# Feed-forward stage: routing weights repeated over partitions through DRAM, shared chunks first, SiLU in one activation

## The chip, the core and the metric

The program runs on 1 core of one Trainium2 chip. The metric is the device time of one launch in microseconds (us); lower is better. The kernel before takes 3927.09 us, the median of 3 runs (3926.58 to 3931.44).

## What is computed

One transformer layer on x of shape 16 x 1024 x 256 in float32: attention (16 heads of 16), a residual and a layer norm, then a feed-forward stage, a residual and a layer norm. Only the feed-forward stage is touched. Cut to it:

```python
sg = xf @ shared_gate_w.T; su = xf @ shared_up_w.T          # 512 shared hidden units
shared_out = silu(sg) * su @ shared_down_w.T
topk_idx, w, _ = _route(xf, router_w, correction_bias)      # sigmoid scores, 2 of 4 groups, 4 of 16 experts
combine = zeros((S, E)).at[arange(S)[:, None], topk_idx].add(w)
g = einsum('sc,ech->esh', xf, gate_w); u = einsum('sc,ech->esh', xf, up_w)   # 16 experts x 64 units
h = silu(g) * u
hw = h * combine.T[:, :, None]                              # one weight for each token and expert
routed = einsum('esh,ehc->sc', hw, down_w)
return shared_out + routed
```

Every expert is computed for every token; the routing weight `combine` is zero where an expert was not chosen.

## The kernel before

`attention` runs first and leaves its normalised rows in a DRAM tensor `x1`; `feed_forward` (L813) reads them. The two are separate blocks, one after the other. In `feed_forward` the 16384 tokens are worked in 32 tiles of 512 (`NTB`, `TB`). The 1024 routed and 512 shared hidden units together form 12 chunks of 128 (`CH`): in the kernel before, chunks 0 to 7 are routed (`CR`, two experts each) and 8 to 11 shared (`CS`). Each engine has its own instruction list, the loop `tiles` runs the tiles in order (the first and the last written out, the others two to a loop round), and semaphores counted by `Steps` order the engines among themselves.

What one chunk c does:

- TensorE, `gate_up` (L1290): 6 products into `psG[:, c % 2]`, 6 into `psU[:, c % 2]` (float16 high and low parts, 512 columns each). Before the first it waits for step `u{c-2}` of VectorE, which frees the banks. For a routed chunk comes one more product, L1309: `pick[:, c]`, a 0/1 matrix, times `cT` puts the two experts' weights on 64 partitions each of `psC`. Then `down` (L1311) of chunk c-2: 12 products of 256 columns into `psD`, after VectorE's `low`.
- ScalarE: L1015 `sig` = sigmoid of `psG`, then `high` (L989) of chunk c-1: float16 copy of `hid`.
- VectorE, `chunk` (L1164): step `g`, L1166: `sig` times `psG` (sigmoid becomes SiLU); `low` (L1074) of chunk c-1: the float16 rest; step `u`, L1176: `hid` = `psU` times `sig`; for a routed chunk step `h`, L1181: `hid` times `psC`.

Beside the chunks of tile i run, at fixed places, the front of tile i+1 and the end of tile i-1. Front: TensorE transposes x (L1274, `front_x`) after chunks 3 and 4, ScalarE copies it out, TensorE makes the router's logits (L1281) after chunk 6, ScalarE takes their sigmoid (L986) after chunk 7's `high`, VectorE does the routing (`router_steps`, at chunks 7 to 9) and `combine` (L1148, chunk 10: three bf16 parts of the weights), TensorE transposes those parts (L1287, `front_comb`, at the end of chunk 11), and VectorE copies them to `cT` (L1162, `copy_comb`, after chunk 11). End of tile i-1: the residual (L1186, step `y`, at chunk 1), statistics and normalised output at chunks 2 and 3, each on VectorE.

SyncE's queue issues the transfers, in a fixed order: in `main` of tile i it waits for `y` of tile i-1 and loads `xb` of tile i+1 (L928), then waits for the normalised rows and stores tile i-1 (L942). The first products of `front_x` at chunk 3 need that `xb`. Before the first tile, a setup loads and transposes the weights, finds their largest values (L1042), brings them to a common scale across partitions (L975, GpSimd) and splits them into two float16 parts.

Of the kernel before, what the change touches and what calls it, by code (L numbers as in the profile page):

```python
# [812 lines left out]
def feed_forward(nc, x1, rw, cb, gw, uw, dw, sgw, suw, sdw, out):  # L813
    with ExitStack() as ctx:
        def sb(name, shape, dt=F32):
            return ctx.enter_context(nc.sbuf_tensor(name, shape, dt))
# [4 lines left out]
        def sem(name):  # L821
            return ctx.enter_context(nc.semaphore(name))
# [19 lines left out]
        id32 = sb("id32b", [P, P])  # L842
        idb = sb("idb", [P, P], BF16)
        lower = sb("lower", [P, 4, 4])
        pick = sb("pick", [P, CR, P], BF16)
        xb = sb("xb", [P, 2, SUB, D])
        xT = sb("xTb", [P, 2, 2, TB])
        cT = sb("cT", [P, 2, TB], BF16)
        sig = sb("sig", [P, 2, TB])
# [16 lines left out]
        wsum = sb("wsum", [P, SUB])  # L866
        comb = sb("comb", [P, SUB, P], BF16)
        y = sb("yb", [P, SUB, D])
# [7 lines left out]
        psC, psF = ps("psC", [P, TB]), ps("psF", [P, TB])  # L876
        psFh = psF[:].bitcast(BF16)

# [12 lines left out]
                  *[f"taken{s}" for s in range(SUB)], "esel", "w", "ws", "wr", "rec",  # L891
                  "comb", "c1", "r1", "c2", "r2", "c3", "cT"]
        DV_F = Steps(sem("dve_front"), RSTEPS)
        PE_C = Steps(sem("pe_chunk"), [f"{n}{c}" for c in range(CH) for n in ("gate", "up", "comb")[:3 if c < CR else 2]])
        down_done = sem("down_done")
        sig_done = sem("sig_done")
        high_done, low_done = sem("high_done"), sem("low_done")
        DV_C = Steps(sem("dve_chunk"), [f"{n}{c}" for c in range(CH) for n in ("g", "u", "h")[:3 if c < CR else 2]])
        DV_L = Steps(sem("dve_lnb"), ["y"] + [f"s{i}" for i in range(SUB)] + [f"a{i}" for i in range(SUB)] + [*RSQRT]
# [22 lines left out]
        def last_of(c):  # L922
            return f"h{c}" if c < CR else f"u{c}"

        @block.sync
        def _(sp):
            def load(i, k):
                sp.dma_start(xb[:, k], rows(x1, i)).then_inc(x_loaded[k], 16)  # L928

            def prologue():  # L930
                load(0, 0)
                sp.dma_start(rl[0:E], rw).then_inc(shared_loaded, 16)
                sp.dma_start(cbias[:], cb.partition_broadcast(P)).then_inc(shared_loaded, 16)
                for half in range(2):
                    sp.dma_start(wg[:, half, 0:CR, :].rearrange("p c (e h) -> p (c e) h", e=2),
                                 gw[:, P * half:P * half + P, :].rearrange("e c h -> c e h")).then_inc(loads[0], 16)
                sp.dma_start(wd[:, 0:CR, :], dw.rearrange("(c e) h o -> (e h) c o", e=2)).then_inc(loads[2], 16)
                sp.sem_inc(stored, 16)

            def store(i):  # L940
                DV_L.wait(sp, i, f"n{SUB - 1}")
                sp.dma_start(rows(out, i), y[:]).then_inc(stored, 16)  # L942

            def main(i, k, edge):
                if edge != "last":
                    if edge != "first":
                        DV_L.wait(sp, i - 1, "y")
                    load(i + 1, 1 - k)
                if edge != "first":
                    store(i - 1)  # L950

            def tail():
                store(NTB - 1)
                sp.wait_ge(stored, 16 * (NTB + 1))
            tiles(sp, prologue, main, tail)

        @block.gpsimd
        def _(pool):
# [3 lines left out]
                                         pattern=[[-1, P]], channel_multiplier=1))  # L962
            link(nc.gpsimd.tensor_copy(idb[:], id32[:]))
            link(nc.gpsimd.memset(lower[:], 1.0))
            link(nc.gpsimd.affine_select(out=lower[:], in_=lower[:], compare_op=ALU.is_gt, fill=0.0, base=0,
                                         pattern=[[1, 4], [-1, 4]], channel_multiplier=0))
            link(nc.gpsimd.memset(pick[:], 0.0))
            for part in range(3):
                v = pick[:].rearrange("p c (e h) -> p c e h", e=2)
                link(nc.gpsimd.affine_select(out=v, in_=v, compare_op=ALU.not_equal, fill=1.0, base=-E * part,  # L970
                                             pattern=[[-2, CR], [-1, 2], [0, EH]], channel_multiplier=1))
            link(nc.gpsimd.memset(comb[:], 0.0))
            assert c[0] == FPOOL_SETUP
# [4 lines left out]
        def _(act):  # L978
# [17 lines left out]
            def prologue():  # L996
                for src, dst in ((sgw, sgl), (suw, sul), (sdw, sdl)):
                    act.dma_start(dst[:], src.rearrange("(s p) d -> p s d", p=P)).then_inc(shared_loaded, 16)
                for half in range(2):
                    act.dma_start(wu[:, half, 0:CR, :].rearrange("p c (e h) -> p (c e) h", e=2),  # L1000
                                  uw[:, P * half:P * half + P, :].rearrange("e c h -> c e h")).then_inc(loads[1], 16)
# [6 lines left out]
            def main(i, k, edge):  # L1008
                for c in range(CH):
# [3 lines left out]
                    elif edge != "first":  # L1013
                        DV_C.wait(act, i - 1, f"u{CH - 2 + c}")
                    nc.scalar.activation(sig[:, c % 2, :], psG[:, c % 2, :], ACT.Sigmoid,  # L1015
                                         scale=unscale[:, 0:1]).then_inc(sig_done, 1)
# [9 lines left out]
        def _(dve):  # L1026
            V = nc.vector

            banks = [psG[:, 0], psG[:, 1], psU[:, 0], psU[:, 1], psD[:, 0], psD[:, 1]]
            dsts = [wg[:, 0, CR:], wg[:, 1, CR:], wu[:, 0, CR:], wu[:, 1, CR:], wd[:, CR:, 0:P], wd[:, CR:, P:2 * P]]  # L1030
            for n, (bank, dst) in enumerate(zip(banks, dsts)):
# [116 lines left out]
            def combine(i, k):  # L1148
                c1, c2, c3 = (comb[:, :, E * n:E * n + E] for n in range(3))
                tt(i, "comb", w[:], w[:], wsum[:].unsqueeze(2).to_broadcast([P, SUB, E]), ALU.mult, "rec")  # L1150
                DV_F.wait(dve, i, "comb")
                step(DV_F, V.tensor_copy(c1, w[:]))
                tt(i, "r1", w[:], w[:], c1, ALU.subtract, "c1")
                DV_F.wait(dve, i, "r1")
                step(DV_F, V.tensor_copy(c2, w[:]))
                tt(i, "r2", w[:], w[:], c2, ALU.subtract, "c2")
                DV_F.wait(dve, i, "r2")
                step(DV_F, V.tensor_copy(c3, w[:]))

            def copy_comb(i, k):  # L1160
                PE_F.wait(dve, i, "comb")
                step(DV_F, V.tensor_copy(cT[:, k, :], psFh[:, 0:TB]))  # L1162

            def chunk(i, k, c, edge):  # L1164
                dve.wait_ge(sig_done, i * CH + c + 1)
                step(DV_C, V.scalar_tensor_tensor(out=sig[:, c % 2], in0=psG[:, c % 2], scalar=unscale[:, 0:1],  # L1166
                                                  in1=sig[:, c % 2], op0=ALU.mult, op1=ALU.mult))
                if c:
# [4 lines left out]
                if c >= 2 or edge != "first":  # L1173
                    dve.wait_ge(low_done, i * CH + c - 1)
                DV_C.wait(dve, i, f"g{c}")
                step(DV_C, V.scalar_tensor_tensor(out=hid[:, c % 2], in0=psU[:, c % 2], scalar=unscale[:, 1:2],  # L1176
                                                  in1=sig[:, c % 2], op0=ALU.mult, op1=ALU.mult))
                if c < CR:
                    PE_C.wait(dve, i, f"comb{c}")
                    DV_C.wait(dve, i, f"u{c}")  # L1180
                    step(DV_C, V.tensor_tensor(hid[:, c % 2], hid[:, c % 2], psC[:], ALU.mult))  # L1181

# [32 lines left out]

            def main(i, k, edge):
                steps = router_steps(i + 1, 1 - k)
                for c in range(CH):
                    chunk(i, k, c, edge)
                    if edge != "first":  # L1220
# [23 lines left out]
            def tail():  # L1244
# [3 lines left out]
                norm_out(NTB - 1)  # L1248
            tiles(dve, prologue, main, tail)

        @block.tensor
        def _(pe):
# [15 lines left out]
            def front_x(i, k, a, load):  # L1268
                if a == 0:
                    pe.wait_ge(x_loaded[k], load * 16 + 16)  # L1270
                else:
                    AC_F.wait(pe, i, "h0")
# [11 lines left out]
            def front_comb(i, k):  # L1284
                DV_F.wait(pe, i, "c3")
                for s in range(SUB):
                    mm = pe.transpose(psFh[:, P * s:P * s + P], comb[:, s, :], idb[:])  # L1287
                step(PE_F, mm)

            def gate_up(i, k, c, edge):  # L1290
                for w_, ps_, name in ((wg16, psG, "gate"), (wu16, psU, "up")):
# [9 lines left out]
                    step(PE_C, mm)  # L1301
                if c == 0:
                    DV_F.wait(pe, i, "cT")
                if c < CR:
                    if c:
                        DV_C.wait(pe, i, f"h{c - 1}")
                    elif edge != "first":
                        DV_C.wait(pe, i - 1, f"h{CR - 1}")
                    step(PE_C, pe.matmul(psC[:], pick[:, c, :], cT[:, k, :], start=True, stop=True))  # L1309

# [47 lines left out]

FPOOL_SETUP = 10
MAXIMA = 7 + 3  # L1360
# [27 lines left out]
```

## Time and profile before

The profiled execution took 3930.72 us, of which the span shown in the trace is 3929.0 us; its mean granted TensorE clock was 0.979. Its time is 3.63 us above the median of the runs.

| | attention and gap, 0 to 2226 us | setup of feed-forward, 2226 to 2276 us | 32 tiles and end, 2276 to 3929 us |
|---|---|---|---|
| what it is | not touched | weights, first tile's front and routing | the loop of chunks |

| engine, whole span | busy us | share |
|---|---|---|
| TensorE matmul | 3693.0 | 94% |
| TensorE weight load (beside the matmuls) | 1665.1 | 42% |
| VectorE | 3072.8 | 78% |
| ScalarE | 2501.3 | 64% |
| GpSimd | 686.8 | 17% |

The shares are means over stages that differ: in the feed-forward loop TensorE is busy all the time and ScalarE a third of it. The program was read in the order: page, busy time by stretch, the groups by line and form within the loop, the chain that ended last, the timeline of one tile, then the DMA view. In a timeline, a row gives the start, the duration of the merged instructions, engine, line, operation and tiles; a matmul's own end is modelled, so the distance from one start to the next is the better measure of what TensorE spends.

### The profile page before, as it was taken

Reading aid. Unit: us, or ns where it says so; the run is one execution under the profiler, and the core shown is the slowest. Engines: PE = TensorE matmul, PEld = TensorE weight load, DVE = VectorE, ACT = ScalarE, POOL = GpSimd, SP = SyncE. Lnnn points to the kernel's source line nnn. Section 1 sums busy time; section 2 is a strip of 40 time slices with the busy share of each in tenths; the row PEclk is TensorE's granted clock in tenths of the full one; section 3 lists DMA queues with packets and bytes.
Section 4 is the critical chain, followed back from the end, with each engine's and each line's share of the span. In section 5 each row is a group of like instructions: output and inputs, shape, how many; then the busy total and the mean of one; then the engine's idle time right before and its main releaser. Section 6 shows DMA issues by size and latency. Waiting matters only on the chain. (4 is left out here: it accounts for less than half of the span.)

```text
span 3929.0 us, 85564 instructions
## 1 busy us (share of the span) xinstructions
PE 3693.0 (94%) x28314; PEld 1665.1 (42%) x28314; DVE 3072.8 (78%) x8053; ACT 2501.3 (64%) x3000; POOL 686.8 (17%) x1459
## 2 busy tenths in 40 slices
PE   2799999999999999999999589999999999999998
PEld 1233323233233232333332246666666666666665
DVE  8678778777787787778872478888888888888887
ACT  0799999999999898999999433333333333333332
POOL 4232333233323332333231000000000000000000
PEclk7899999999999999999999789999999999999999
DMA  3333333333333332333330300000000000000000
GB/s 79 68 68 68 68 80 79 69 68 79 80 68 68 79 79 69 68 79 79 68 71 28 81 12 23 17 22 19 19 22 22 22 22 22 22 22 22 16 22 17
DMA packets 498016, 195.05 MB, mean 50 GB/s; under 512 B 412752, under 2 KB 497376, under 8 KB 497632
## 3 DMA queue, kind: packets, MB, share of 16 engines
q1 hardware_dynamic: 490544, 187.49, 20.7%
q10 hardware_dynamic: 7088, 3.02, 0.3%
q8 instruction: 170, 2.79, 0.3%
q14 instruction: 214, 1.75, 0.1%
HBM read 56.25 MB, written 33.55 MB: 23 GB/s over the span
## 5 line engine op out<-in xcount | busy, mean ns | idle before, releaser
L414 ACT ACTIVATE prob<-psS 128x1024 f32<-128x1024 f32 x2048 | 1952.5, 1025 | 233.4 <-PE psS L709 222.3
L721 PE MATMUL psO<-prob,v_stat 128*32 128x512 f32 x8192 | 1095.7, 607 | 3.0 <-POOL v_stat L376 2.0
L1015 ACT ACTIVATE sig<-psG,unscale 128x512 f32<-128x512 f32 x384 | 263.8, 687 | 1105.8 <-PE psG L1299 1034.6
L709 PE MATMUL psS<-qk 64*128 64x512 f16 x4096 | 779.2, 385 | 99.7 <-ACT prob L414 37.7
L709 PEld LDWEIGHTS psS<-qk 64*128 64x128 f16 x4096 | 196.9, 93 | 1128.4 <-ACT prob L414 1053.4
L1299 PE MATMUL psG<-xT,w_f 128*128 128x512 f16 x2304 | 561.1, 380 | 17.9 <-DVE w_f L1066 17.9
L1319 PE MATMUL psD<-w_f,hid 128*128 128x256 f16 x4608 | 565.6, 273 | 0.3 <-DVE hid L1077 0.3
L1299 PE MATMUL psU<-xT,w_f 128*128 128x512 f16 x2304 | 561.2, 380 | 0.0
L1319 PEld LDWEIGHTS psD<-w_f,hid 128*128 128x128 f16 x4608 | 450.8, 98 | 134.1 <-DVE hid L1077 0.6
L1166 DVE SCALAR_TENSOR_TENSOR sig<-psG,unscale,sig 128x512 f32<-128x512 f32 x384 | 286.9, 747 | 213.7 <-ACT sig L1015 202.5
L1299 PEld LDWEIGHTS psU<-xT,w_f 128*128 128x128 f16 x2304 | 225.8, 98 | 272.8 <-issue 1.7
L680 PE MATMUL pr<-wqkv,xT 64*128 64x256 f16 x4416 | 306.5, 273 | 7.4 <-DVE v_all L508 7.4
L1299 PEld LDWEIGHTS psG<-xT,w_f 128*128 128x128 f16 x2304 | 224.6, 99 | 207.2 <-DVE w_f L1066 18.1
L554 DVE STREAM_TRANSPOSE osb<-psO 128x512 f32<-128x512 f32 x128 | 91.7, 716 | 257.8 <-PE psO L721 257.7
L1176 DVE SCALAR_TENSOR_TENSOR hid<-psU,unscale,sig 128x512 f32<-128x512 f32 x384 | 286.1, 745 | 1.1 <-PE psU L1299 1.1
L721 PEld LDWEIGHTS psO<-prob,v_stat 128*32 128x32 f32 x8192 | 161.4, 108 | 288.3 <-issue 264.4
L1077 DVE TENSOR_TENSOR hid<-hid 128x512 f16<-128x512 f32 x384 | 262.0, 682 | 0.8 <-ACT hid L994 0.7
L324 POOL TENSOR_TENSOR x_parts<-x_tile,x_inv 128x512 f16<-128x512 f32 x128 | 142.7, 1135 | 632.6 <-DVE x_un L450 481.0
L680 PEld LDWEIGHTS pr<-wqkv,xT 64*128 64x128 f16 x4416 | 218.3, 95 | 71.6 <-DVE v_all L508 8.7
L994 ACT CAST hid<-hid 128x512 f16<-128x512 f32 x384 | 234.1, 610 | 6.4 <-DVE hid L1176 1.6
L374 POOL TENSOR_TENSOR pspare<-id 128x1 f32<-128x1 f32 x504 | 119.1, 236 | 666.7 <-PE psO L721 613.9
L1181 DVE TENSOR_TENSOR hid<-hid,psC 128x512 f32<-128x512 f32 x256 | 176.1, 688 | 26.6
(185 smaller groups left out, 3392.8 us busy)
## 6 DMA issues: line engine op xcount, KB each, us to landing
x_tile<-in_L_attn_x SPq DMA_DIRECT2D x64, 256.0 KB, 3.3
y<-in_L_attn_x SPq DMA_DIRECT2D x16, 1024.0 KB, 6.7
x<-y SPq DMA_DIRECT2D x16, 1024.0 KB, 4.4
xb<-x SPq DMA_DIRECT2D x32, 512.0 KB, 3.8
out<-yb SPq DMA_DIRECT2D x32, 512.0 KB, 2.9
qk<-parts SPq DMA_TRANSPOSE x128, 4.5
xT<-x_parts SPq DMA_TRANSPOSE x64, 3.8
w_f<-in_L_ffn_gate_w SPq DMA_DIRECT2D x2, 512.0 KB, 14.1
```

The costliest lines, as they stand in the source:

```text
L414: nc.scalar.activation(prob[:, n % 8, :], psS[:, n % 2, :], ACT.Exp, scale=DH ** -0.5 / (QS * QS)).then_inc(exp_done, 1)
L680: mm = pe.matmul(banks[:, e, 0:D], xT[r, buf, xp, tiles[e], c, :], wqkv[r, wp, c, slot, :], start=(c == 0 and xp == wp), stop=(c == 3 and ...
L709: mm = pe.matmul(psS[:, n % 2, 512 * e:512 * e + 512], qk[r, par, 1, pair, P * s:P * s + P], qk[r, par, 0, pair, 512 * h:512 * h + 512], s ...
L721: mm = pe.matmul(psO[32 * j:32 * j + 32, h, :], vstat[:, s, j].rearrange("p a d -> p (a d)"), prob[:, (4 * s + 2 * h + j // 2) % 8, 512 * ...
L994: nc.scalar.copy(hid16[:, c % 4, 0, :], hid[:, c % 2, :]).then_inc(high_done, 1)
L1015: nc.scalar.activation(sig[:, c % 2, :], psG[:, c % 2, :], ACT.Sigmoid, scale=unscale[:, 0:1]).then_inc(sig_done, 1)
L1077: V.tensor_tensor(hid16[:, c % 4, 1, :], hid[:, c % 2, :], hid16[:, c % 4, 0, :], ALU.subtract).then_inc(low_done, 1)
L1166: step(DV_C, V.scalar_tensor_tensor(out=sig[:, c % 2], in0=psG[:, c % 2], scalar=unscale[:, 0:1], in1=sig[:, c % 2], op0=ALU.mult, op1=ALU ...
L1176: step(DV_C, V.scalar_tensor_tensor(out=hid[:, c % 2], in0=psU[:, c % 2], scalar=unscale[:, 1:2], in1=sig[:, c % 2], op0=ALU.mult, op1=ALU ...
L1181: step(DV_C, V.tensor_tensor(hid[:, c % 2], hid[:, c % 2], psC[:], ALU.mult))
L1299: mm = pe.matmul(ps_[:, c % 2, :], w_[:, wp, a, c, :], xT16[:, k, xp, a, :], start=(a == 0 and wp == xp), stop=(a == 1 and wp == 1))
L1319: mm = pe.matmul(psD[:, s // 2, D * (s % 2):D * (s % 2) + D], hid16[:, c % 4, hp, P * s:P * s + P], wd16[:, wp, c, :], start=(c == 0 and s ...
```

## The change

In words:

1. **The product per routed chunk goes.** L1309 and the matrix `pick` are removed, with `idb` and the three bf16 parts. `front_comb` now transposes the float32 weights `w` (16 columns), and `copy_comb` copies 16 rows of 512 float32 to `cT`.
2. **The weights go through DRAM.** A new function `spread_comb` on SyncE's queue waits for `cT`, stores it to a DRAM tensor `comb_rows` (16 rows of 2 KB), waits for that to land, and issues four loads that repeat each row over 64 partitions of a new tile `spread` (float32, 128 x 8 x 512 for each of two buffers). The four loads together fill 2 MB per tile, 512 KB each. It stands behind the store of tile i-1 and ahead of the `xb` load of the next round. Step `h` multiplies by `spread` in SBUF in place of `psC` in PSUM.
3. **The order of the chunks.** Shared chunks are 0 to 3 and routed ones 4 to 11. `h` waits for half the loads at chunk 4 and for the others at chunk 8.
4. **SiLU.** ScalarE computes Silu of `psG` directly; VectorE's step `g` is removed. The router's Sigmoid stays at chunk 7.
5. GpSimd's setup loses `pick`, `idb` and `comb` (6 instructions of 10).

The diff, cut to its core:

```diff
@@ -840,12 +840,11 @@
-        pick = sb("pick", [P, CR, P], BF16)
+        spread = sb("spread", [P, 2, CR, TB])
...
-        cT = sb("cT", [P, 2, TB], BF16)
+        cT = sb("cT", [E, TB])
@@ -864,7 +863,7 @@
-        comb = sb("comb", [P, SUB, P], BF16)
+        comb_rows = nc.dram_tensor("comb_rows", [2, E, TB], F32, kind="Internal")
@@ -889,13 +887,15 @@
-                  "comb", "c1", "r1", "c2", "r2", "c3", "cT"]
+                  "comb", "cT"]
...
-        PE_C = Steps(sem("pe_chunk"), [f"{n}{c}" for c in range(CH) for n in ("gate", "up", "comb")[:3 if c < CR else 2]])
+        comb_stored, comb_spread = sem("comb_stored"), [[sem(f"comb_spread{k}{h}") for h in range(2)] for k in range(2)]
+        spread_passed = sem("spread_passed")
+        PE_C = Steps(sem("pe_chunk"), [f"{n}{c}" for c in range(CH) for n in ("gate", "up")])
...
-        DV_C = Steps(sem("dve_chunk"), [f"{n}{c}" for c in range(CH) for n in ("g", "u", "h")[:3 if c < CR else 2]])
+        DV_C = Steps(sem("dve_chunk"), [f"{n}{c}" for c in range(CH) for n in ("u", "h")[:1 if c < CS else 2]])
@@ -920,7 +920,7 @@
         def last_of(c):
-            return f"h{c}" if c < CR else f"u{c}"
+            return f"u{c}" if c < CS else f"h{c}"
@@ -932,10 +932,27 @@
                 for half in range(2):
-                    sp.dma_start(wg[:, half, 0:CR, :].rearrange("p c (e h) -> p (c e) h", e=2),
+                    sp.dma_start(wg[:, half, CS:CH, :].rearrange("p c (e h) -> p (c e) h", e=2),
                                  gw[:, P * half:P * half + P, :].rearrange("e c h -> c e h")).then_inc(loads[0], 16)
-                sp.dma_start(wd[:, 0:CR, :], dw.rearrange("(c e) h o -> (e h) c o", e=2)).then_inc(loads[2], 16)
+                sp.dma_start(wd[:, CS:CH, :], dw.rearrange("(c e) h o -> (e h) c o", e=2)).then_inc(loads[2], 16)
                 sp.sem_inc(stored, 16)
+                spread_comb(0, 0, "first")
+
+            def spread_comb(i, k, edge):
+                DV_F.wait(sp, i, "cT")
+                sp.sem_inc(spread_passed, 1)
+                sp.dma_start(comb_rows[k], cT[:]).then_inc(comb_stored, 16)
+                sp.wait_ge(comb_stored, 16 * i + 16)
+                sp.sem_inc(spread_passed, 1)
+                if edge == "":
+                    DV_C.wait(sp, i - 2, f"h{CH - 1}")
+                    sp.sem_inc(spread_passed, 1)
+                for early in range(2):
+                    cs = slice(CR // 2 * early, CR // 2 * early + CR // 2)
+                    for e in range(2):
+                        rows_of = comb_rows[k].rearrange("(c e) t -> e c t", e=2)[e][cs]
+                        sp.dma_start(spread[EH * e:EH * e + EH, k, cs],
+                                     rows_of.unsqueeze(0).to_broadcast([EH, CR // 2, TB])).then_inc(comb_spread[k][early], 16)
@@ -948,6 +965,8 @@
                     store(i - 1)
+                if edge != "last":
+                    spread_comb(i + 1, 1 - k, edge)
@@ -960,16 +979,9 @@
-            link(nc.gpsimd.tensor_copy(idb[:], id32[:]))
...
-            link(nc.gpsimd.memset(pick[:], 0.0))
-            for part in range(3):
-                v = pick[:].rearrange("p c (e h) -> p c e h", e=2)
-                link(nc.gpsimd.affine_select(out=v, in_=v, compare_op=ALU.not_equal, fill=1.0, base=-E * part,
-                                             pattern=[[-2, CR], [-1, 2], [0, EH]], channel_multiplier=1))
-            link(nc.gpsimd.memset(comb[:], 0.0))
@@ -1012,7 +1024,7 @@
                         DV_C.wait(act, i - 1, f"u{CH - 2 + c}")
-                    nc.scalar.activation(sig[:, c % 2, :], psG[:, c % 2, :], ACT.Sigmoid,
+                    nc.scalar.activation(sig[:, c % 2, :], psG[:, c % 2, :], ACT.Silu,
                                          scale=unscale[:, 0:1]).then_inc(sig_done, 1)
@@ -1146,25 +1158,15 @@
             def combine(i, k):
-                c1, c2, c3 = (comb[:, :, E * n:E * n + E] for n in range(3))
                 tt(i, "comb", w[:], w[:], wsum[:].unsqueeze(2).to_broadcast([P, SUB, E]), ALU.mult, "rec")
-                DV_F.wait(dve, i, "comb")
-                step(DV_F, V.tensor_copy(c1, w[:]))
-                tt(i, "r1", w[:], w[:], c1, ALU.subtract, "c1")
-                DV_F.wait(dve, i, "r1")
-                step(DV_F, V.tensor_copy(c2, w[:]))
-                tt(i, "r2", w[:], w[:], c2, ALU.subtract, "c2")
-                DV_F.wait(dve, i, "r2")
-                step(DV_F, V.tensor_copy(c3, w[:]))
...
                 PE_F.wait(dve, i, "comb")
-                step(DV_F, V.tensor_copy(cT[:, k, :], psFh[:, 0:TB]))
-
-            def chunk(i, k, c, edge):
-                dve.wait_ge(sig_done, i * CH + c + 1)
-                step(DV_C, V.scalar_tensor_tensor(out=sig[:, c % 2], in0=psG[:, c % 2], scalar=unscale[:, 0:1],
-                                                  in1=sig[:, c % 2], op0=ALU.mult, op1=ALU.mult))
+                if not (isinstance(i, int) and i == 0):
+                    dve.wait_ge(comb_stored, 16 * i)
+                step(DV_F, V.tensor_copy(cT[:], psF[0:E, 0:TB]))
+
+            def chunk(i, k, c, edge, h):
                 if c:
@@ -1172,13 +1174,14 @@
                     dve.wait_ge(low_done, i * CH + c - 1)
-                DV_C.wait(dve, i, f"g{c}")
+                dve.wait_ge(sig_done, i * CH + c + 1)
                 step(DV_C, V.scalar_tensor_tensor(out=hid[:, c % 2], in0=psU[:, c % 2], scalar=unscale[:, 1:2],
                                                   in1=sig[:, c % 2], op0=ALU.mult, op1=ALU.mult))
-                if c < CR:
-                    PE_C.wait(dve, i, f"comb{c}")
+                if c >= CS:
+                    if c in (CS, CS + CR // 2):
+                        dve.wait_ge(comb_spread[k][c > CS], h * 32 + 32)
                     DV_C.wait(dve, i, f"u{c}")
-                    step(DV_C, V.tensor_tensor(hid[:, c % 2], hid[:, c % 2], psC[:], ALU.mult))
+                    step(DV_C, V.tensor_tensor(hid[:, c % 2], hid[:, c % 2], spread[:, k, c - CS], ALU.mult))
@@ -1268,6 +1277,8 @@
                     pe.wait_ge(x_loaded[k], load * 16 + 16)
+                    if not (isinstance(i, int) and i == 0):
+                        DV_F.wait(pe, i - 1, "cT")
                 else:
@@ -1282,9 +1293,9 @@
-                DV_F.wait(pe, i, "c3")
+                DV_F.wait(pe, i, "comb")
...
-                    mm = pe.transpose(psFh[:, P * s:P * s + P], comb[:, s, :], idb[:])
+                    mm = pe.transpose(psF[0:E, P * s:P * s + P], w[:, s, :], id32[:])
@@ -1299,14 +1310,6 @@
                     step(PE_C, mm)
-                if c == 0:
-                    DV_F.wait(pe, i, "cT")
-                if c < CR:
-                    if c:
-                        DV_C.wait(pe, i, f"h{c - 1}")
-                    elif edge != "first":
-                        DV_C.wait(pe, i - 1, f"h{CR - 1}")
-                    step(PE_C, pe.matmul(psC[:], pick[:, c, :], cT[:, k, :], start=True, stop=True))
...
```

Left out of it: the slices that put the shared weights in chunks 0 to 3 and the routed ones in 4 to 11, the loop of VectorE written out so that it can count the landings (`h` in `chunk`), and `FPOOL_SETUP` from 10 to 4.

## Rows read from the trace of the kernel before

**Rows 1.** One tile: busy PE, PEld, DVE, ACT, POOL; clock; DMA share; GB/s.
```profile
2942.80:2994.13 51.33, 51.33 (x328) 31.76 (x326) 42.78 (x115) 16.63 (x29) 0.00 (x0) 1.00 0.06 21
```

**Rows 2.** Chain that ended last, logits of two tiles, 18 tiles apart.
```profile
2921.32 1.69 PE psF L1281 x16
...
3845.20 1.69 PE psF L1281 x16
```

**Rows 3.** The same chain in the last tile, gate products and one routed product.
```profile
3894.70 0.22 PE psC L1309
...
3904.24 1.29 PE psG L1299 x6
...
3908.14 1.29 PE psG L1299 x6
```

**Rows 4.** Timeline of TensorE at chunk 3 and at the end of chunk 11.
```profile
2907.93 0.60 PE L1274 MATMUL psF<-id32b,xb 128*128 128x128 f32 x4
...
2908.37 1.46 PE L1299 MATMUL psG<-xT,w_f 128*128 128x512 f16 x6
...
2942.57 0.39 PE L1287 MATMUL psF<-idb,comb 128*128 128x128 bf16 x4
...
2942.80 1.46 PE L1299 MATMUL psG<-xT,w_f 128*128 128x512 f16 x6
```

**Rows 5.** Groups by line and form, 2300 to 3800 us, on VectorE and ScalarE.
```profile
L1176 DVE SCALAR_TENSOR_TENSOR hid<-psU,unscale,sig 128x512 f32<-128x512 f32 x351 | 261.5, 745 | 0.0
L1166 DVE SCALAR_TENSOR_TENSOR sig<-psG,unscale,sig 128x512 f32<-128x512 f32 x350 | 261.5, 747 | 189.1 <-ACT sig L1015 178.1 <-issue 10.9
L1015 ACT ACTIVATE sig<-psG,unscale 128x512 f32<-128x512 f32 x350 | 240.4, 687 | 1009.0 <-PE psG L1299 940.1 <-DVE hid L1176 68.9
L994 ACT CAST hid<-hid 128x512 f16<-128x512 f32 x350 | 213.4, 610 | 3.6
L1181 DVE TENSOR_TENSOR hid<-hid,psC 128x512 f32<-128x512 f32 x235 | 161.7, 688 | 24.4
```

**Rows 6.** Timeline of the setup: the bf16 parts, the maxima and the all-reduce.
```profile
2255.92 0.20 DVE L1152 CAST comb<-w 128x64 bf16<-128x64 f32 x1
...
2257.00 6.61 DVE L1042 TENSOR_REDUCE w_max<-w_f 128x1 f32<-128x3072 f32 x2
...
2263.83 0.39 POOL L975 PARTITION_ALL_REDUCE w_all<-w_max  x1 [31.01 <-DVE w_max L1042]
```

**Rows 7.** Timeline: copy of the weights, residual, and the next load on SyncE's queue.
```profile
2943.00 0.42 DVE L1162 COPY cT<-psF 128x512 bf16<-128x512 bf16 x1
...
2951.85 1.28 DVE L1186 SCALAR_TENSOR_TENSOR yb<-psD,unscale,xb 128x1024 f32<-128x1024 f32 x1
...
2953.33 0.39 SPq L928 DMA_DIRECT2D xb<-x  x1
```

**Rows 8.** Chain that ended last, in the setup.
```profile
2226.81 8.91 DMA sd_load<-in_L_ffn_shared_down_w
```

**Rows 9.** ScalarE's groups over the whole feed-forward stage: its one table load.
```profile
L986 ACT ACT_TABLE_LOAD x1 | 1.3, 1283 | 0.0
```

**Rows 10.** DMA issues, 2300 to 3800 us: KB each, median us to landing.
```profile
xb<-x SPq DMA_DIRECT2D x29, 512.0 KB, 3.7
out<-yb SPq DMA_DIRECT2D x29, 512.0 KB, 2.9
```

**Rows 11.** DMA queue, 2901.99 to 2906 us, one `xb` load: packets, MB, share.
```profile
q1 hardware_dynamic: 528, 0.52, 43.3%
```

**Rows 12.** DMA queue, 5.5 to 6.5 us: attention's biases, each row repeated over 128 partitions.
```profile
q1 hardware_dynamic: 200, 0.18, 72.7%
```

**Rows 13.** DMA, 2233.8 to 2235 us: packets by size, then both queues.
```profile
DMA packets 639, 0.42 MB, mean 354 GB/s; under 512 B 491, under 2 KB 491, under 8 KB 639
...
q10 hardware_dynamic: 317, 0.34, 80.2%
q1 hardware_dynamic: 322, 0.08, 30.0%
```

More of the change, by code:

```diff
@@ L842, in feed_forward @@
         id32 = sb("id32b", [P, P])
-        idb = sb("idb", [P, P], BF16)
         lower = sb("lower", [P, 4, 4])
-        pick = sb("pick", [P, CR, P], BF16)
+        spread = sb("spread", [P, 2, CR, TB])
         xb = sb("xb", [P, 2, SUB, D])
         xT = sb("xTb", [P, 2, 2, TB])
-        cT = sb("cT", [P, 2, TB], BF16)
+        cT = sb("cT", [E, TB])
         sig = sb("sig", [P, 2, TB])
@@ L876, in feed_forward @@
         psC, psF = ps("psC", [P, TB]), ps("psF", [P, TB])
-        psFh = psF[:].bitcast(BF16)
         loads = [sem(n) for n in ("gate_loaded", "up_loaded", "down_loaded")]
@@ L999, in prologue @@
                 for half in range(2):
-                    act.dma_start(wu[:, half, 0:CR, :].rearrange("p c (e h) -> p (c e) h", e=2),
+                    act.dma_start(wu[:, half, CS:CH, :].rearrange("p c (e h) -> p (c e) h", e=2),
                                   uw[:, P * half:P * half + P, :].rearrange("e c h -> c e h")).then_inc(loads[1], 16)
@@ L1029, in _ @@
             banks = [psG[:, 0], psG[:, 1], psU[:, 0], psU[:, 1], psD[:, 0], psD[:, 1]]
-            dsts = [wg[:, 0, CR:], wg[:, 1, CR:], wu[:, 0, CR:], wu[:, 1, CR:], wd[:, CR:, 0:P], wd[:, CR:, P:2 * P]]
+            dsts = [wg[:, 0, 0:CS], wg[:, 1, 0:CS], wu[:, 0, 0:CS], wu[:, 1, 0:CS], wd[:, 0:CS, 0:P], wd[:, 0:CS, P:2 * P]]
             for n, (bank, dst) in enumerate(zip(banks, dsts)):
@@ L1214, in prologue, with main @@
                 scale_weights()
-            def main(i, k, edge):
+            def main(i, k, edge, h):
                 steps = router_steps(i + 1, 1 - k)
                 for c in range(CH):
-                    chunk(i, k, c, edge)
+                    chunk(i, k, c, edge, h)
                     if edge != "first":
@@ L1248, in tail @@
                 norm_out(NTB - 1)
-            tiles(dve, prologue, main, tail)
+            prologue()
+            main(0, 0, "first", 0)
+            with dve.Fori(0, (NTB - 2) // 2) as h:
+                for odd in range(2):
+                    main(h * 2 + 1 + odd, 1 - odd, "", h + odd)
+            main(NTB - 1, 1, "last", NTB // 2 - 1)
+            tail()
         @block.tensor
@@ L1356, in _ @@
                 down(NTB - 1, c, False)
-FPOOL_SETUP = 10
+FPOOL_SETUP = 4
 MAXIMA = 7 + 3
```

## The prediction

> **What bounds the kernel now.** The page shows TensorE busy 94% of the span, but that is a mean over stages. The stage that the change touches is read by itself: the busy time by stretch over one tile [rows 1] has TensorE busy for all 51.33 us, at a granted clock of 1.00, VectorE for 42.78, ScalarE for 16.63, GpSimd for none, and the DMA engines 6% of the time. The chain that ended last says the same in order of time: it steps through the products of every tile, and 18 tiles lie 923.88 us apart [rows 2], 51.33 us each. So in the 32 tiles a microsecond that TensorE no longer spends is a microsecond of the kernel, until something else arrives late; what another engine no longer spends is worth nothing by itself. Attention, before 2226 us, is not touched.
>
> **The product per routed chunk.** In the chain a routed product (512 columns) takes 0.22 us [rows 3]; six such take 1.29, or 0.215 each, and I use that. A shared chunk, which has none, is 3.90 us from one gate product to the next [rows 3]. Eight go per tile: 8 x 0.215 = 1.72 us.
>
> **The transposes of the weights.** They stay, four per tile, but in float32. Four bf16 ones move the next product by 0.23 us and four float32 ones of 128 columns, those of x, by 0.44 [rows 4]. The new ones load only 16 columns as weights but pass the same 128, so the cost lies between 0 and 0.21 more; I take 0.21, the nearest row in type. TensorE per tile: -1.72 + 0.21 = -1.51 us, in 32 tiles -48.3 us.
>
> **VectorE.** Per tile it loses 12 `g` steps at 0.747 us (9.0 us) and five small steps of the bf16 parts; `h` stays at 0.688, now from SBUF [rows 5]. The five are worth 1.08 us in the setup, from the first of them to the next group [rows 6]. The copy to `cT` is float32: 0.42 us before [rows 7], at most 0.69 like the other float32 work on 512 columns [rows 5]. That is roughly 33 us of work in a tile of 49.8 us, so it isn't the next bound. In the loop all this is worth 0. In the setup VectorE is the path: the maxima start when the bf16 parts are done, and the all-reduce, the scaling and the first product follow [rows 6]. The 1.08 us is gained once. The copy to `cT` there lies beside GpSimd's all-reduce of 0.39 us, so at most 0.3 is lost; I take 0. GpSimd's shorter setup is worth 0: the chain goes through the load of the shared down weights [rows 8], which the first transposes wait for, not through GpSimd.
>
> **ScalarE and the tables.** Silu for Sigmoid on the same shape: 0.687 us, taken as unchanged. Before, the whole stage has one table load, 1.283 us [rows 9]. If Silu and Sigmoid do not share a table there will be two per tile, around the router's sigmoid at chunk 7, 64 in all and 82 us of ScalarE. Is it covered? The gate product of chunk c+2 waits for `u` of chunk c. Between the end of gate c and the start of gate c+2 TensorE has the up product (1.29) and `down` of an earlier chunk (3.90 - 2 x 1.29 = 1.32), then a whole chunk of 3.90: 6.5 us. The path through the other engines is 0.69 + 0.75 us [rows 5] and some 0.2 of waits: 4.9 us to spare, against 2.57 for two loads. I take 0; without the cover it would be up to 2.6 x 31 = 80 us. The Trainium skill (ScalarE: Activation LUTs, "Table sets: the hidden batching unit") says to batch activations by table set rather than alternate, which speaks against this edit. Its section "What ACT_TABLE_LOAD costs" puts a switch at about 2.66 us with a drain; two would be an estimated 5.3 us, 0.4 over that slack, so at most 12 us over 31 tiles. The trace agrees on the load itself.
>
> **The order of chunks.** Shared first means that the weights are not needed before chunk 4, and that chunks 1 to 3, where the residual and the normalisation stand, lose `h`. Its cost is at the end: the last chunk now has an `h`, and after the last product nothing covers it: 0.69 us, once.
>
> **The transfers.** Per tile there is a store of 32 KB and four loads of 512 KB on SyncE's queue. They stand ahead of the next `xb` load, which `front_x` needs at chunk 3. This is the one place where the change can lose much, so I time it from the tile's first gate product. Before, `cT` was done at 0.62 us, the residual ended at 10.3 and `xb` was issued at 10.5 [rows 4, 7]; it landed 3.7 later [rows 10], at 14.2, against a need at 4 x 4.115 = 16.5. After:
> - `cT`: 0.62, plus `h` of chunk 11 (0.69), plus up to 0.27: about 1.5.
> - The store: the 512 KB one lands in 2.9 us [rows 10], so this one in less; between 1.2 and 2.9, I take 2.0. Landed at 3.5.
> - The four loads move 2.10 MB. An `xb` load keeps 16 engines busy 43.3% of 4.01 us for 0.52 MB, or 3.34 us per MB [rows 11]: 7.0 us. The slow end is attention's biases, one row read for 128 partitions, 0.727 us for 0.18 MB [rows 12]: 4.04 per MB, 8.5 us. The fast end is packets of 2 KB: in a stretch with 148 of them and 491 small ones, a small one takes 0.30 x 1.2 x 16 / 322 = 18 ns, and 148 then share 15.4 - 3.0 us, 84 ns each [rows 13]; 1024 on 16 engines make 5.4 us. I take 7.0, as it is between the two. An `xb` load lands 3.7 - 1.75 = 1.95 us later than its data alone would take, so the last of the four lands at 3.5 + 1.95 + 7.0 = 12.5 (10.0 to 14.9).
> - The first half is due at chunk 4's `h`, after 4 x 3.90 + 2.6 = 18.2 us; hidden.
> - `xb`: the residual comes two products (0.43) and perhaps one `h` (0.69) earlier, so the issue is at 9.5 to 10.1, and alone it would land near 13.5. Behind the four: 12.5 + 1.75 = 14.2. It is due at 4 x 3.90 = 15.6. Hidden, by 1.4 us. At the slow ends it is 16.6, 1.0 late, and 30 tiles would lose 30 us.
>
> The Trainium skill (DMA: Bandwidth & Descriptors, "Queues, rings and completion order") says that descriptors on each DMA engine are consumed in ring order, which puts `xb` behind the four loads as I have it; no two transfers meet on this queue in the loop before, so no row there shows it.
>
> **Sum.** -48.3 - 1.1 + 0.7 = -48.7 us. The profiled execution took 3930.7, so 3882.0; it stands 3.6 over the median, so 3878.4 for the median. TensorE's tile is 49.8 us.
>
> **Rivals.**
> - *The queue bites a little* (`xb` late by under 1.5 us): for it, the slow corner above; against it, that needs the late store and the slow rate together. 3880 to 3923; at the corner 3908.
> - *The queue bites hard* (the other side): 64 partitions read the same row of 2 KB, and reads of one place don't go in parallel. Against it: the biases, also repeated, went at 4.04 us per MB while another queue ran. It decides from `xb` landing at 17.1, that is when the loads take over 9.9 us, 4.7 us per MB. At half as slow again as the biases (6.06 per MB, 12.7 us) `xb` lands at 19.9, 4.3 late: 30 x 4.3 - 48.7 = +80, or 4007.
> - *The tables reach TensorE*: 64 switches of which up to the whole 2.57 us per tile comes through, 3878 + 80 = 3958. Against it: 4.9 us of slack.
> - *The change does not free what it says*: float32 transposes or waits cost more than the rows of x suggest. One microsecond per tile gives 3910.
>
> **Chances.** Forecast 0.75, a little late 0.09, hard 0.11, tables 0.02, does less 0.03. From these: faster 0.83, within 0.2% 0.04, slower 0.13; 0.2% (8 us) is about what a measurement of this kernel can tell from no change. The unknown costs of the forecast itself (transposes 0 to 0.21, so 7 us lower; the switch's 12 us higher) reach from 3871 to 3890. The range goes on to the slow corner of the queue, 3870 to 3908, which leaves out part of the first rival and most of the others, under 2 in 10.
>
> **What would show it.** TensorE without idle in the loop and tiles 49.8 us apart: the forecast. A wait of TensorE before L1274's transposes at chunk 3 (put down to the DMA of `xb`): the queue; the time to landing of `spread` and `xb` then gives its size, 9 to 10 us for the last load and under 5 for `xb` if I am right. Table loads: 64 or 0. VectorE near 33 us per tile. The first gate product about 1.1 us earlier after the setup begins. The forecast falls if any wait stands ahead of TensorE in each tile.

## The result, and the profile after

The changed kernel takes 3913.77 us (median of 6, 3910.53 to 3918.28); the kernel before, beside it, 3926.84 (3925.48 to 3932.18). The ratio is 0.9963, 95% interval 0.9952 to 0.9974: faster by 0.4%, where 1.2% was forecast, and 6 us above the range. About a quarter of the expected gain arrived.

The first part of the page of the changed kernel, busy us and share by engine:

```profile
PE 3650.2 (93%) x28058; PEld 1642.4 (42%) x28058; DVE 2801.5 (72%) x7509; ACT 2581.3 (66%) x3063; POOL 682.1 (17%) x1453
```

VectorE has lost 271 us and TensorE 43, and the span only 20: the share of TensorE went down, so something now makes it wait. (The profiled execution before stands 3.9 us above the median beside it and this one 3.2 below its own, so the two spans differ by 7 us more than the medians, 20.2 in place of 13.1. What follows by stage is of these two executions.) The chain that ended last, of the changed kernel: start, duration, what. These rows answer to [rows 2, 6, 8].

```profile
2223.92 9.12 DMA sd_load<-in_L_ffn_shared_down_w
...
2253.17 6.61 DVE w_max L1054 x2
...
2271.77 2.74 PE psG L1310 x6
...
2909.73 1.69 PE psF L1292 x16
...
2940.80 6.66 DMA xb<-x
...
2960.38 1.69 PE psF L1292 x16
...
3826.72 1.69 PE psF L1292 x16
```

Between 2909.73 and 3826.72 lie 18 tiles, 50.94 us each, where 49.8 was forecast and 51.33 was the time before. And a transfer stands in the chain in every tile, `xb`. The chain of the kernel before has none in the loop.

The waits of the changed kernel, 2300 to 3800 us: engine, line and tile, who was waited for, us in total, times, longest.

```profile
DVE hid L1089 <- ACT hid L1006: 447.3, 293, 2.5
ACT L1027 <- PE psG L1310: 33.5, 29, 1.2
PEld psF L1285 <- issue: 33.1, 29, 1.9
PE psF L1285 <- DMA xb<-x: 25.1, 29, 1.6
```

TensorE waits for `xb` once in every tile, ahead of the transposes at chunk 3. Its weight load stands still for 33.1 / 29 = 1.14 us (the matmul's own wait is shorter by the modelled end of the product before).

The DMA issues over the same stretch, with KB each and median us to landing. These rows answer to [rows 10].

```profile
spread<-comb_rows SPq DMA_DIRECT2D x116, 512.0 KB, 7.9
xb<-x SPq DMA_DIRECT2D x29, 512.0 KB, 6.8
out<-yb SPq DMA_DIRECT2D x29, 512.0 KB, 2.9
comb_rows<-cT SPq DMA_DIRECT2D x30, 32.0 KB, 1.6
```

And one tile's way to that wait, from its timeline. These rows answer to [rows 4, 7].

```profile
2930.77 0.60 PE L1298 MATMUL psF<-id32b,w 128*16 128x128 f32 x4
...
2931.21 1.46 PE L1310 MATMUL psG<-xT,w_f 128*128 128x512 f16 x6
2931.67 0.67 DVE L1167 COPY cT<-psF 16x512 f32<-16x512 f32 x1
...
2932.44 0.33 SPq L944 DMA_DIRECT2D comb_rows<-cT  x1
...
2934.25 2.56 SPq L954 DMA_DIRECT2D spread<-comb_rows  x4
...
2940.80 0.40 SPq L928 DMA_DIRECT2D xb<-x  x1
...
2947.58 0.66 PE L1285 MATMUL psF<-id32b,xb 128*128 128x128 f32 x4 [0.61 <-DMA xb<-x]
```

`cT` is done 1.13 us after the tile's first gate product, the four loads are issued from 3.04 on, `xb` is issued at 9.59 and lands 6.66 later, at 16.25. The transposes were due at 15.6. What the loads do in between, from the DMA view of 2937 to 2943 us of the changed kernel (GB/s in 40 slices, then packets):

```profile
GB/s 164 205 137 191 219 287 287 259 232 314 232 218 232 218 205 218 218 218 218 191 191 205 205 218 205 314 218 218 232 218 218 218 218 205 218 219 178 191 219 218
DMA packets 689, 1.32 MB, mean 220 GB/s; under 512 B 45, under 2 KB 45, under 8 KB 689
```

An even 220 GB/s, 4.5 us per MB, for 2.1 MB: 9.5 us where I had 7.0 and at worst 8.5. With it, and with the loads issued at 3.04, the prediction's own sum for `xb` is 3.04 + 1.95 + 9.5 + 1.75 = 16.24, beside the 16.25 measured. This tile is one of the milder ones: its `xb` takes 6.66 us to land, the median is 6.8 and the longest 7.7.

Against the profiled execution before, the span is 20.2 us shorter (3908.8 to 3929.0). Of it 2.9 us lie ahead of the feed-forward, which was not changed (2223.92 to 2226.81 of [rows 8]); 0.94 in the setup, up to the last maxima (2253.17 to 2257.00 of [rows 6]); 16.4 in the loop and the end, where 47.6 were forecast. The missing 31 us are 30 tiles at 1.04.

### The profile page after: what moved, and what is told of

Its sections match the earlier page's. It is cut to its first block and busy times, and to the rows that moved or that the text cites. A ratio compares the mean times of both kernels' runs of the same rounds, so it can differ in the third digit from the quotient of the medians.

```text
span 3908.8 us, 83965 instructions
## 1 busy us (share of the span) xinstructions
PE 3650.2 (93%) x28058; PEld 1642.4 (42%) x28058; DVE 2801.5 (72%) x7509; ACT 2581.3 (66%) x3063; POOL 682.1 (17%) x1453
## 5 line engine op out<-in xcount | busy, mean ns | idle before, releaser
L1184 DVE TENSOR_TENSOR hid<-hid,spread 128x512 f32<-128x512 f32 x256 | 177.2, 692 | 9.0
L515 DVE TENSOR_TENSOR qkn<-qkn 128x256 f32<-128x256 f32 x128 | 161.6, 1262 | 4.4
```

Of the source, the lines that this page charges most:

```text
L515: step(S, V.tensor_tensor(qkn[:, :, 0:2], qkn[:, :, 0:2], qkn[:, :, 2:4], ALU.add))
L1184: step(DV_C, V.tensor_tensor(hid[:, c % 2], hid[:, c % 2], spread[:, k, c - CS], ALU.mult))
```

## The experiments

**My theory** was then: TensorE gained its 1.51 us per tile and gives 1.1 of it back at chunk 3, because `xb` is queued behind four loads that go at 220 GB/s. **The rivals**: the product frees less than I thought; the table loads or VectorE's work cost TensorE time; or what delays `xb` is the number of transfers and not their bytes. And within the theory it was open why the rate is 220 GB/s.

**1. The late half behind `xb`.** The loads for chunks 8 to 11, not due before chunk 8, go behind the next `xb` load (cut to the order of the queue, with two remarks added):

```diff
...
                     load(i + 1, 1 - k)
+                spread_half(k, 1)            # the two loads of chunks 8 to 11 of tile i
                 if edge != "first":
                     store(i - 1)
                 if edge != "last":
                     spread_comb(i + 1, 1 - k, edge)    # now issues the early half alone
```

> The changed kernel with the two loads of chunks 8 to 11 issued behind the next xb load in place of ahead of it; the two of chunks 4 to 7 stay where they are. Theory (queue): in the changed kernel the xb load lands late because four loads of 512 KB stand ahead of it, and TensorE waits for it at chunk 3, about 1.1 us in each of 30 tiles. Here only two stand ahead, so the wait goes, xb lands in about 3.7 us, a tile takes 49.8 us (50.9 in the changed kernel) and the time is 3913.8 - 34 = about 3880. Rival (the product and its transposes free less than 1.51 us per tile, or the tables cost TensorE time): the wait for xb is not what matters, and the time stays at 3905 to 3914.

Measured: 3879.89 us, ratio to the kernel before 0.9875 (95% interval 0.9858 to 0.9891, as in the brackets behind each ratio below). TensorE is busy for every microsecond of three stretches of 400 us, of which one stands here (us busy of PE, PEld, DVE, ACT, POOL, then clock, DMA share, GB/s):

```profile
2700.00:3100.00 400.00, 400.00 (x2544) 250.47 (x2543) 275.13 (x779) 153.60 (x248) 0.00 (x0) 1.00 0.25 64
```

Two tiles of its chain:

```profile
2900.22 1.69 PE psF L1295 x16
2950.04 1.69 PE psF L1295 x16
```

And its DMA issues:

```profile
spread<-comb_rows SPq DMA_DIRECT2D x120, 512.0 KB, 6.5
xb<-x SPq DMA_DIRECT2D x30, 512.0 KB, 4.1
```

A tile is 49.82 us, as forecast for the change itself; `xb` lands in 4.1. The first rival falls: the product and its transposes are worth what the sum said. This version beats both kernels.

**2. The bytes or the transfers.**

```diff
-                        rows_of = comb_rows[k].rearrange("(c e) t -> e c t", e=2)[e][cs]
+                        cols = 8 if edge == "" else TB
+                        rows_of = comb_rows[k].rearrange("(c e) t -> e c t", e=2)[e][cs][:, 0:cols]
...
```

> The changed kernel with the four loads cut to the first 8 of 512 columns of each row from the third tile on, so the routed chunks use old weights for the rest; every instruction and every wait stays, 2 MB per tile becomes 32 KB. Theory (queue, the bytes matter): TensorE does not wait for xb, tile 49.8 us, about 3880. Rival (what delays xb is the number of descriptors or the issue of four transfers on SyncE's queue, not the bytes): still 1024 descriptors per tile, so xb stays near 6.8 us to landing and the time near 3913.

Measured: 3877.59 us (ratio 0.9870, 0.9854 to 0.9887). The same four issues with the same rows:

```profile
xb<-x SPq DMA_DIRECT2D x30, 512.0 KB, 3.8
...
spread<-comb_rows SPq DMA_DIRECT2D x116, 8.0 KB, 2.9
```

It is the bytes. And as nearly nothing but TensorE's own gain is left here, it is about what an arrangement of the transfers can still give: 2.3 us below experiment 1.

**3. Why 220 GB/s: the source or the destination?** Two kernels, each with the same number of loads and bytes. The first reads different rows for each partition:

```diff
-                        rows_of = comb_rows[k].rearrange("(c e) t -> e c t", e=2)[e][cs]
...
+                        n = 2 * early + e
+                        rows_of = x1[TB * n:TB * n + TB, :].rearrange("(p c a) d -> p c (a d)", c=CR // 2, a=2)
```

> The changed kernel with the four loads read from 2 MB of different rows of x1 (2 KB each) in place of 16 rows read 64 times each, so the weights are wrong; same number, size and destination. The loads took about 10 us for 2.1 MB (4.7 us per MB) against the 7.0 that I forecast. Theory A (reading one row for many partitions is what is slow): the last load lands in about 6 to 7 us of data time, the wait for xb goes, 3880 to 3885. Theory B (the destination, 64 partitions per load, sets the rate): nothing changes, 3912 to 3915 and about 7.9 us median to landing.

The second writes all 128 partitions in each load, two chunks in place of four, and leaves out the other expert's weights:

```diff
+                        n = CR // 2 * early + CR // 4 * e
+                        rows_of = comb_rows[k][2 * n:2 * n + CR // 4]
...
-                        sp.dma_start(spread[EH * e:EH * e + EH, k, cs], ... to_broadcast([EH, CR // 2, TB])
+                        sp.dma_start(spread[:, k, n:n + CR // 4], ... to_broadcast([P, CR // 4, TB])
```

> The changed kernel with each of the four loads going to all 128 partitions and 2 chunks, in place of 64 partitions and 4 chunks; one expert's row for both halves, so the weights are wrong. Same bytes, same number of descriptors, rows repeated 128 times. Theory A (repeated source): as slow as before or slower, 3912 or more. Theory B (64 partitions at a time is slow): data at 350 GB/s or so in place of 220, 2.1 MB in about 6 us, no wait for xb, about 3880.

Measured: 3901.99 us (0.9928, 0.9912 to 0.9945) with different rows and 3877.37 us (0.9871, 0.9855 to 0.9888) with 128 partitions. From the DMA views, different rows (2937 to 2943 us):

```profile
DMA packets 208, 1.31 MB, mean 218 GB/s; under 512 B 48, under 2 KB 48, under 8 KB 48
```

and 128 partitions (2923 to 2926.5 us):

```profile
DMA packets 314, 1.14 MB, mean 325 GB/s; under 512 B 36, under 2 KB 36, under 8 KB 314
```

Reading each row 64 times is not what is slow: different rows, in packets even larger (160 of 208 were 8 KB or more), go at 218 GB/s too, and TensorE still waits. The time is some 12 us shorter all the same, outside both theories: `xb` lands 0.3 us sooner per tile (6.5 for 6.8), and why it does stays open. Writing 64 partitions at a time is slow: over 128 the same bytes go at 325, and at 318 over the 6 us from 2922.4. But in this run the packets were larger too, so:

**4. 128 partitions with packets of 2 KB.** The two rows of a load no longer lie side by side in DRAM:

```diff
-                        rows_of = comb_rows[k][2 * n:2 * n + CR // 4]
+                        rows_of = comb_rows[k].rearrange("(c e) t -> e c t", e=2)[0][n:n + CR // 4]
```

> As the run with each load over 128 partitions, but the two rows of a load do not lie side by side in DRAM, so packets stay 2 KB as in the changed kernel (they were up to 4 KB there); weights wrong. If the 64 partitions per load set the rate: still near 325 GB/s, no wait for xb, 3876 to 3880. Rival (the larger packets made it fast): back to 220 GB/s and 3905 to 3914.

Measured: 3877.88 us (0.9867, 0.9850 to 0.9883). Its DMA view from 2924 to 2930 us, packets of 2 KB again:

```profile
DMA packets 940, 1.82 MB, mean 303 GB/s; under 512 B 52, under 2 KB 55, under 8 KB 940
```

The rate falls a little, from 318 to 303, and stays far from 220; the larger packets were not what made it fast. So the destination it is. These two runs also write two rows to each partition where the changed kernel writes four, but `xb` writes four to each of 128 partitions at 3.34 us per MB [rows 11], so that is not it. The Trainium skill says just this (SBUF — State Buffer, "Door 1: The DMA port swizzle"): partitions 0 to 63 reach only one half of the DMA side's 16 ports, of about 436 GB/s in all. Half of that is 218, and the runs measured 218 to 220. By that section each of the four loads, 64 partitions wide, was bound to half the rate from the start. No run here tried a load that fills both halves of the partitions with their own expert's rows, so whether the right weights can be had at 300 GB/s stays open; by experiment 2 it would be worth some 2 us over experiment 1.

**5. The other side of the decision.** A fifth load of 512 KB into a tile that nobody reads, ahead of `xb`; and later one of 256 KB (`CR // 4` for `CR // 2`):

```diff
...
+                sp.dma_start(extra[0:EH], comb_rows[k].rearrange("(c e) t -> e c t", e=2)[0][0:CR // 2]
+                             .unsqueeze(0).to_broadcast([EH, CR // 2, TB])).then_inc(extra_loaded, 16)
```

> The changed kernel with a fifth load of 512 KB, into a tile that nobody reads, issued behind the four and ahead of xb. Theory (queue): 0.52 MB at 220 GB/s is 2.4 us more that xb stands behind, TensorE waits 2.4 us longer at chunk 3 in 30 tiles, 3914 + 72 = about 3986, slower than the kernel before: my rival of the other side, with its point of decision between four and five loads. Rival (xb and the loads share the engines rather than queue, or other slack takes it up): less than half of that, under 3950.

Measured: 4069.84 us, ratio 1.035 (1.0332 to 1.0367). Slower than the kernel before, as said, but by 156 us over the changed kernel and not 72. Its wait for `xb`:

```profile
PE psF L1293 <- DMA xb<-x: 116.2, 28, 5.6
```

One such wait and what follows it, from the timeline:

```profile
3018.00 1.11 PE L1293 MATMUL psF<-id32b,xb 128*128 128x128 f32 x4 [3.26 <-DMA xb<-x]
...
3018.90 2.64 PE L1318 MATMUL psG<-xT,w_f 128*128 128x512 f16 x6
```

The busy time by stretch, once over 400 us of the loop and once over the 2 us behind that wait (the clock stands ahead of the DMA share):

```profile
2700.00:3100.00 400.00, 371.20 (x2242) 226.12 (x2241) 244.93 (x699) 136.88 (x220) 0.00 (x0) 0.95 0.28 65
...
3019.00:3021.00 2.00, 2.00 (x6) 0.66 (x5) 0.00 (x0) 0.00 (x0) 0.00 (x0) 0.50 0.77 262
```

The wait is 116.2 / 28 = 4.15 us per tile, 3.3 more than the 25.1 / 29 = 0.87 of the changed kernel, where 0.52 MB at 220 GB/s make 2.4. Behind it the granted clock is 0.50, the 1.2 GHz level: six gate products take 2.64 us in place of 1.46. In the changed kernel, with waits of up to 1.6 us, the clock in the loop stays at 1.00. To part the two prices, the smaller load:

> The changed kernel with a fifth load of 256 KB ahead of xb. The one of 512 KB cost 156 us and not 72: TensorE waited 4.15 us per tile in place of 0.87, and after each wait the granted clock was lower for the next gate products. Theory A (a longer wait also costs the clock, a short one of about 2.3 us does not): 1.2 us more per tile, 3950, clock 1.00 in the loop. Theory B (the clock falls after this wait too): 3950 + about 45 = 3995, mean clock in the loop 0.95. Theory C (a fifth load costs more than its bytes): 5 us per tile as with the larger one, 4065.

Measured: 3994.63 us, ratio 1.0162 (1.0145 to 1.0179). Its wait for `xb`:

```profile
PE psF L1293 <- DMA xb<-x: 73.3, 29, 3.4
```

Two of these, with the gate products behind them, from the timeline:

```profile
2937.71 0.65 PE L1293 MATMUL psF<-id32b,xb 128*128 128x128 f32 x4 [2.54 <-DMA xb<-x]
2938.20 2.23 PE L1318 MATMUL psG<-xT,w_f 128*128 128x512 f16 x6
...
2991.79 0.65 PE L1293 MATMUL psF<-id32b,xb 128*128 128x128 f32 x4 [2.36 <-DMA xb<-x]
2992.28 1.46 PE L1318 MATMUL psG<-xT,w_f 128*128 128x512 f16 x6
```

The wait is now 2.53 us per tile. Of the 29 such waits from 2300 to 3900 us, 22 are followed by slow gate products (1.94 us and more for six) and 7 are not. The length of the wait alone does not part the two: the clock fell after one of 1.96 us and stayed after one of 2.58.

```profile
3743.30 0.65 PE L1293 MATMUL psF<-id32b,xb 128*128 128x128 f32 x4 [1.96 <-DMA xb<-x]
3743.78 2.27 PE L1318 MATMUL psG<-xT,w_f 128*128 128x512 f16 x6
...
3851.92 0.65 PE L1293 MATMUL psF<-id32b,xb 128*128 128x128 f32 x4 [2.58 <-DMA xb<-x]
3852.41 1.46 PE L1318 MATMUL psG<-xT,w_f 128*128 128x512 f16 x6
```

Theory B's number, 3995, was met within 1 us, and that is in part luck: it had 36 us of wait and 45 of clock at a mean of 0.95. Measured are 1.66 us per tile of longer wait, which make 50, and so at most 31 for the clock, whose mean in the loop is 0.97 to 0.98. Theory B is right that the clock falls after this wait too. But in both runs the wait grew by 1.4 times what the added bytes take at 220 GB/s (1.66 for 1.2, 3.3 for 2.4), so something of theory C holds as well, and what it is stays open.

**6. The SiLU edit alone.** First the kernel before with only that edit, then experiment 1 with it undone:

```diff
-                    nc.scalar.activation(sig[:, c % 2, :], psG[:, c % 2, :], ACT.Sigmoid,
+                    nc.scalar.activation(sig[:, c % 2, :], psG[:, c % 2, :], ACT.Silu,
...
-                step(DV_C, V.scalar_tensor_tensor(out=sig[:, c % 2], in0=psG[:, c % 2], scalar=unscale[:, 0:1],
-                                                  in1=sig[:, c % 2], op0=ALU.mult, op1=ALU.mult))
```

> The kernel before with only the SiLU edit: Silu on ScalarE, step g of VectorE gone, routed product and order of chunks as before. Theory: VectorE drops by 9 us per tile and ScalarE gains two table loads per tile, both beside TensorE, and the time does not change: within 2 us of the kernel before. Rival (the switches delay a gate product): slower by up to 80 us.

> The kernel with the late half behind xb (3879.9 us), with Sigmoid and VectorE's step g put back, so no table switches and 9 us per tile more on VectorE. Theory (both lie beside TensorE's work): no change, 3878 to 3882. Rivals: the 62 table loads reach TensorE, then it is faster, down to 3860; or VectorE's relief matters once the product is gone, then it is slower, 3885 or more.

Measured, the first of these: 3929.47 us, ratio 0.9997 (0.9987 to 1.0006); the second: 3878.96 us, ratio 0.9867 (0.9851 to 0.9884), beside the 0.9875 of experiment 1. No difference either way. In the kernel before with Silu, ScalarE's groups over the feed-forward show 64 table loads:

```profile
L986 ACT ACT_TABLE_LOAD x32 | 41.1, 1283 | 0.6
L1015 ACT ACT_TABLE_LOAD x32 | 41.1, 1283 | 41.1 <-PE psG L1296 41.1
```

and of 400 us TensorE is busy all and VectorE 272, for 333 in the kernel before. That is 7.9 us less per tile and not 9.0, as the profile has a step of VectorE begin up to some 0.08 us before the one ahead of it ends:

```profile
2700.00:3100.00 400.00, 400.00 (x2531) 247.93 (x2529) 272.15 (x790) 149.15 (x243) 0.00 (x0) 1.00 0.06 20
```

**7. The order of the chunks.** Experiment 1 with the routed chunks first again (cut; the slices of the weights change with it):

```diff
...
-                if c >= CS:
-                    if c in (CS, CS + CR // 2):
+                if c < CR:
+                    if c in (0, CR // 2):
```

> The kernel with the late half behind xb (3879.9 us), with the routed chunks first again (0 to 7) and the shared ones last. Theory: the order of chunks is what hides the transfers. The first two loads land about 10 us after the tile's first gate product, and step h of chunk 0 wants them at 2.8; VectorE waits there 7 us with the residual behind it, so that y comes near 13.5 in place of 9.3, down of chunk 0 waits 3 us, and xb is issued 4 us later and lands near 18 against a need at 15.6. 3 to 5 us per tile, 3970 to 4040, slower than the kernel before. Rival (VectorE's slack takes the wait up, as it stands 17 us idle per tile): within 5 us of 3880.

Measured: 4090.85 us, ratio 1.0413 (1.0395 to 1.0430). Waits:

```profile
DVE hid L1187 <- DMA spread<-comb_rows: 167.4, 28, 6.5
...
PE psD L1325 <- DVE yb L1192: 126.6, 28, 5.1
```

VectorE waits 6.0 us per tile for the loads, and TensorE 4.5 for `y` in `down` of chunk 0, the path I had given. Thirty times 4.5 are 136 of the 211 us over experiment 1. The clock in the loop is 0.95 to 0.96, which I had left out, and the rest is put down to it; no run parts the two. `xb` took 4.1 us to land and no wait for it shows: I had expected it late, but TensorE had already waited.

## Why the prediction was right and wrong

- *What bounds the kernel, and TensorE's gain*: right. -1.51 us per tile were forecast, and with the wait out of the way a tile takes 49.82 us in place of 51.33 (experiment 1).
- *The float32 transposes*: right, four of them move the next product by 0.44 us (2930.77 to 2931.21), like those of x.
- *VectorE and the setup*: 0.94 us for 1.08. VectorE is busy 34.3 us per tile (269.3 of 400 us) for "roughly 33", which costs nothing. The copy to `cT` took 0.67 us, 0.69 at most was said. `h` from SBUF is 0.692 us against 0.688.
- *ScalarE and the tables*: right as to the time, nothing (experiment 6). The two loads per tile came, 1.283 us each, and no time was lost by them, as worked out from the 4.9 us of slack. From the timeline, the router's sigmoid behind its load, and the load for the next Silu:

```profile
2914.06 1.28 ACT L998 ACT_TABLE_LOAD   x1
...
2915.35 0.22 ACT L998 ACTIVATE sc<-psF 128x64 f32<-128x64 f32 x1
...
2916.73 1.28 ACT L1027 ACT_TABLE_LOAD   x1 [1.15 <-PE psG L1310]
```

  The sigmoid starts 0.01 us after its load ends. The Trainium skill (ScalarE: Activation LUTs, "What ACT_TABLE_LOAD costs") has some 1.4 us for a drain beside the load, and they did not show here. The second load starts only when the gate product is done, though ScalarE stood idle before it: it is the one that lies on the path from that product to `u`. The rule of the Trainium skill to batch activations by table set (ScalarE: Activation LUTs, "Table sets: the hidden batching unit") is borne out in ScalarE's time, 64 loads for one, and has no price behind a slack of this size.
- *The order of the chunks*: right, and it decides more than I said: with the routed chunks first even the kernel of experiment 1 is 162 us slower than the kernel before (experiment 7).
- *The transfers*: here one term failed, the time of the four loads. `cT`, 1.13 us (1.5 said), the store, 1.6 (2.0), the issue of `xb`, 9.59 (9.5 to 10.1), and the queueing of `xb` behind the loads were as worked out, or better. The loads were given 7.0 us, and 8.5 as an upper bound. They took 9.5, worked out from 220 GB/s, and with that in its place the sum gives the landing of `xb` that was measured. Both rows behind the bound were of transfers that write all 128 partitions (`xb`, and biases repeated over 128); none was of 64. I had looked at what the rows read, one row for many partitions, and not at what they wrote. The bound was no bound for this operation.
- *The rivals*: the queue "bites a little" had 0.09 and is what happened, and 3913.8 lies in its 3880 to 3923, with the size of the wait near its corner. The queue "bites hard" was one load away (experiment 5), and its price was too low: it had 4.3 us late and 4007, and with waits of 4.15 the run took 4070, as such waits cost the clock too. With 1.4 us of cover on a number that came from two unlike rows, the two deserved more than 0.20 together.
- *The range*: its top was the slow corner, 3908, built on 4.04 us per MB. With 4.55 in the same corner `xb` is 2.05 late and the top 3940. In the middle terms of the forecast it is 1.15 late, which gives 3878.4 + 34.5 = 3913.

## What to carry to other kernels

When a product is taken off the busiest engine by a transfer, price the transfer by rows with the same destination as well as the same size, and ask what stands behind it in its queue and when that is due. Order a queue by when each transfer is needed, not by when its input is ready: half of these loads had 20 us to spare and stood ahead of one that had none. And count a stall of TensorE by the clock as well as by the wait: most of those of 2 us and more were charged twice here.

## What the runs showed of the hardware that I had not expected

- Loads that write 64 partitions at a time ran at 218 to 220 GB/s, whether their rows were repeated or all different; over 128 partitions at 303 (packets of 2 KB) to 325 GB/s.
- With waits of 4.15 us on average TensorE's granted clock fell to 0.50 for the next products. With waits of 2.53 on average it fell after 22 of 29, the shortest of them 1.96 us, and stayed after one of 2.58; with the changed kernel's, of up to 1.6 us, it stayed at 1.00.
- Of a table switch nothing showed beyond the load's 1.283 us, with the next activation 0.01 us behind it.
